# The first mixture of an early-fusion kernel: expert units in pairs on TensorE, and DVE's small work in blocks

## What was changed

On PE a step goes in four quarters v with two units each: spread of unit 2v-1, first layers of 2v and 2v+1, spread of 2v, small work, second layers of 2v-2 and 2v-1, small work. The last spread and the last two second layers of a step move into the next step's first quarter. The small work stands between the spread and the second layers or behind the second layers. `turn_back` of chunk 0 moves into its own step (v=3).

On DVE a step goes in four blocks k: weigh 2k-1, small work, weigh 2k, small work. Before weigh 4 there are `add_chunk` of the group before and four calls of the routing chain, before weigh 6 both halves of the weights; behind weighs 2 and 4 five and six calls, behind weigh 6 `add_chunk` of chunk 0. The norms of the last step come one or two after weighs 0, 2, 4 and 6.

On ACT two gelus stand together, and the evacuations follow them.

The number of instructions does not change, and no arithmetic does.

```diff
@@ -523,42 +523,45 @@
                 mm.then_inc(S("my_mm"), 1)
 
             def step(g, par, ahead, far):
-                for u in range(U):
-                    hidden(g, par, u)
-                    if u == 1 and ahead is not None:
+                for v in range(U // 2):
+                    if v:
+                        spread(g, par, 2 * v - 1)
+                    elif late(g, 1):
+                        spread(g - 1, 1 - par, U - 1)
+                    hidden(g, par, 2 * v)
+                    hidden(g, par, 2 * v + 1)
+                    spread(g, par, 2 * v)
+                    if v == 0 and ahead is not None:
+                        pe.wait_ge(S("mz_ready"), ahead + 1)
+                        turn(pe, "m", ahead, 1 - par, 0)
+                    if v == 1 and ahead is not None:
+                        logits(pe, "m", ahead, 1 - par)
+                    if v == 3:
+                        if late(g, 1):
+                            pe.wait_ge(S("mh_added"), 2 * g)
+                        turn_back(pe, "m", g, 0)
+                    for u in (2 * v - 2, 2 * v - 1):
+                        if u >= 0:
+                            outputs(g, par, u)
+                        elif late(g, 1):
+                            outputs(g - 1, 1 - par, U + u)
+                    if v == 0 and ahead is not None:
                         pe.wait_ge(S("mzt_ready"), 2 * ahead + 1)
                         turn(pe, "m", ahead, 1 - par, 1)
-                    if u >= LAG:
-                        outputs(g, par, u - LAG)
-                    elif late(g, 1):
-                        outputs(g - 1, 1 - par, U + u - LAG)
-                    spread(g, par, u)
-                    if u == 7 and ahead is not None:
-                        if late(g, 1):
-                            pe.wait_ge(S("mh_added"), 2 * g)
-                        else:
-                            pe.wait_ge(S("mlg_used"), ahead + 1)
-                        turn_comb(pe, "m", ahead)
-                    if u == 0 and ahead is not None:
-                        pe.wait_ge(S("mz_ready"), ahead + 1)
-                        turn(pe, "m", ahead, 1 - par, 0)
-                    if u == 1 and ahead is not None:
-                        logits(pe, "m", ahead, 1 - par)
-                    if u == 3 and late(g, 1):
+                    if v == 1 and late(g, 1):
                         if ahead is not None:
                             pe.wait_ge(S("mlg_used"), ahead + 1)
-                        turn_back(pe, "m", g - 1, 0)
-                    if u == 5 and late(g, 1):
-                        pe.wait_ge(S("mh_added"), 2 * g - 1)
                         turn_back(pe, "m", g - 1, 1)
+                    if v == 3 and ahead is not None:
+                        pe.wait_ge(S("mh_added"), 2 * g + 1)
+                        turn_comb(pe, "m", ahead)
 
             pe.wait_ge(S("attn_free"), 1)
             first_pe(pe, "m")
             steps(pe, step)
-            for u in range(U - LAG, U):
-                outputs(NG - 1, 0, u)
-            pe.wait_ge(S("mh_added"), 2 * NG - 2)
-            turn_back(pe, "m", NG - 1, 0)
+            spread(NG - 1, (NG - 1) % 2, U - 1)
+            for u in (U - 2, U - 1):
+                outputs(NG - 1, (NG - 1) % 2, u)
             pe.wait_ge(S("mh_added"), 2 * NG - 1)
             turn_back(pe, "m", NG - 1, 1)
 
@@ -953,37 +956,46 @@
                 v.tensor_tensor(hc[:, u % 4], hact[:, u % 4], ps[:, 4:6, 0:TW], ALU.mult).then_inc(S("mhc_ready"), 1)
 
             def step(g, par, ahead, far):
-                top = top_two(v, "m", ahead) if ahead is not None else None
-                wgt = weights(v, "m", ahead) if ahead is not None else None
-                for u in range(U):
-                    weigh(g, u)
-                    if u == 0 and g == 0:
+                top = top_two(v, "m", ahead) if ahead is not None else iter(())
+                wgt = weights(v, "m", ahead) if ahead is not None else iter(())
+                for k in range(U // 2):
+                    if k:
+                        weigh(g, 2 * k - 1)
+                    elif late(g, 1):
+                        weigh(g - 1, U - 1)
+                    if k == 0 and g == 0:
                         moe_sum_v(v, "m", NG - 1, (NG - 1) % 2)
-                    if top is not None:
-                        for _ in range((0, 2, 4, 0, 6)[u] if u < 5 else 0):
+                    if k == 2 and g == 0:
+                        moe_var_v(v, "m", NG - 1, (NG - 1) % 2)
+                    if k == 2 and late(g, 1):
+                        add_chunk(v, "m", g - 1, 1)
+                    if k == 2:
+                        for _ in range(4):
                             next(top, None)
-                    if u == 3 and g == 0:
-                        moe_var_v(v, "m", NG - 1, (NG - 1) % 2)
-                    if u == 3 and late(g, 1):
-                        add_chunk(v, "m", g - 1, 0)
-                    if wgt is not None and u in (5, 6):
-                        next(wgt)
-                    if u == 5 and late(g, 1):
-                        add_chunk(v, "m", g - 1, 1)
-                    if u == 0 and ahead is None:
+                    if k == 3:
+                        next(wgt, None)
+                        next(wgt, None)
+                    weigh(g, 2 * k)
+                    for _ in range((0, 5, 6, 0)[k]):
+                        next(top, None)
+                    if k == 3:
+                        add_chunk(v, "m", g, 0)
+                    if k == 0 and ahead is None:
                         v.wait_ge(S("mh_added"), 4)
                         v.wait_ge(S("mhz_added"), NG)
                         v.wait_ge(S("mtp_ready"), 2 * NG)
                         norms = next_norms_v(v, "r")
-                    if ahead is None and u < 6:
-                        next(norms)
+                    if ahead is None:
+                        next(norms, None)
+                        if k:
+                            next(norms, None)
 
             for _ in top_two(v, "m", 0):
                 pass
             for _ in weights(v, "m", 0):
                 pass
             steps(v, step)
-            add_chunk(v, "m", NG - 1, 0)
+            weigh(NG - 1, U - 1)
             add_chunk(v, "m", NG - 1, 1)
 
         def mix2_v(v):
@@ -1196,23 +1208,25 @@
                 s.activation(hact[:, u % 4], ps[:, b:b + 2, 0:TW], ACT.Gelu, bias=fb1[:, e:e + 1]).then_inc(S("mh_act"), 1)
 
             def step(g, par, ahead, far):
-                for u in range(U):
-                    act(g, u)
-                    if ahead is not None and u in (0, 1):
-                        evac_z(s, "m", ahead, 1 - par, u)
-                    if u == 2 and late(g, 1):
+                for k in range(U // 2):
+                    act(g, 2 * k)
+                    act(g, 2 * k + 1)
+                    if k == 0 and ahead is not None:
+                        evac_z(s, "m", ahead, 1 - par, 0)
+                    if k == 0 and late(g, 1):
                         evac_out(s, "m", U, g - 1, 1)
-                    if u == 2 and g == 0:
+                    if k == 0 and ahead is not None:
+                        evac_z(s, "m", ahead, 1 - par, 1)
+                    if k == 1 and g == 0:
                         ln_scalar(s, "m", NG - 1, (NG - 1) % 2)
-                    if u == 5 and ahead is not None:
-                        tanh_s(s, "m", ahead)
-                    if u == 6:
+                    if k == 2:
                         evac_out(s, "m", U, g, 0)
-                    if u == 7 and ahead is not None:
+                        if ahead is not None:
+                            tanh_s(s, "m", ahead)
+                    if k == 3 and ahead is not None:
                         evac_comb(s, "m", ahead, 1 - par)
-                    if ahead is None:
-                        if u in (1, 3):
-                            ln_scalar(s, "r", u // 2, u // 2)
+                    if ahead is None and k in (1, 2):
+                        ln_scalar(s, "r", k - 1, k - 1)
 
             first_s(s, "m")
             steps(s, step)
```

## What the kernel has to compute

```python
h = h + _L0_ffn_ref(_layernorm(h), router_w, w1, b1, w2, b2)

logits = tokens @ router_w.T
rw, re = top_k(softmax(logits), 2)
rw = rw / maximum(rw.sum(-1), 1e-12)
combine = zeros((N, 8)).at[arange(N)[:, None], re].set(rw)
out = tokens
for e in range(8):
    hid = gelu(tokens @ w1[e] + b1[e])
    out = out + combine[:, e:e + 1] * (hid @ w2[e] + b2[e])
```

## Baseline

| | us |
|---|---|
| three runs | 1216.99, 1211.69, 1213.42 |
| median | 1213.42 |
| the profiled execution | 1214.38 |
| its span | 1212.6 |
| PE busy in the span | 1085.8 (90%) |
| DVE busy | 723.8 (60%) |
| ACT busy | 435.3 (36%) |
| POOL busy | 254.4 (21%) |

### One profiled run, no edit

One profiled execution on the slowest core, in us unless ns is written; L12 is line 12 of the kernel. 1 busy time (PEld: TensorE's weight loads), 2 busy tenths in 40 slices (PEclk: granted clock), 3 DMA queues, 4 the chain that ended last, 5 costly groups with the idle time before them and its releaser, 6 DMA issues.

```text
span 1212.6 us, 15669 instructions
## 1 busy us (share of the span) xinstructions
PE 1085.8 (90%) x5961; PEld 611.9 (50%) x5961; DVE 723.8 (60%) x1423; ACT 435.3 (36%) x640; POOL 254.4 (21%) x173
## 2 busy tenths in 40 slices
PE   2699967699999699999997999997899999999997
PEld 0234455467676444444443777775444444444443
DVE  1899698634444556666665888885555444454441
ACT  1010145133333244444443333221344454444443
POOL 1000043153444420000002444444111111111100
PEclk9799989799999889999998999996799999999999
DMA  9865030000000000000000000000000002000201
GB/s 185 196 145 113 0 82 1 2 2 1 1 1 1 26 1 1 1 1 1 1 1 0 27 27 27 28 14 1 1 1 1 1 1 52 2 1 1 53 1 36
DMA packets 34602, 31.39 MB, mean 26 GB/s; under 512 B 29216, under 2 KB 30880, under 8 KB 32736
## 3 DMA queue, kind: packets, MB, share of 16 engines
q1 hardware_dynamic: 34032, 29.74, 10.9%
q10 hardware_dynamic: 432, 0.59, 0.2%
q0 software_dynamic: 64, 0.07, 0.0%
HBM read 25.53 MB, written 4.82 MB: 25 GB/s over the span
## 4 chain that ended last, share of the span: by engine, by line
PE 71%; DVE 18%; issue 3%; POOL 3%; ACT 3%; DMA 1%; ACTq 0%; SPq 0%; DVEq 0%; POOLq 0%
PE ps L582 11%; PE ps L591 10%; PE ps L310 9%; PE ps L1483 7%; PE ps L503 5%; PE ps L522 5%; PE ps L574 3%; PE ps L321 3%; PE ps L461 3%; PE ps L296 3%; PE ps L513 2%; POOL rot L1318 2%; PE ps L452 2%; DVE rA L1045 2%; DVE ln_var L359 2%
## 5 line engine op out<-in xcount | busy, mean ns | idle before, releaser
L403 POOL TENSOR_TENSOR ln_rs<-ln_ve,nhalf 128x12 f32<-128x12 f32 x44 | 100.7, 2289 | 448.4 <-DVE ln_ve L360 235.6
L1229 ACT ACTIVATE hc<-ps 128x768 f32<-128x768 f32 x176 | 133.3, 808 | 167.9 <-PE ps L582 167.8
L997 DVE SCALAR_TENSOR_TENSOR zc<-ztm,ps 128x384 f32<-128x384 f32 x176 | 89.7, 551 | 153.2 <-PE ps L574 153.2
L582 PE MATMUL ps<-zc,gw1x 64*128 64x384 f32 x704 | 139.7, 516 | 0.0
L591 PE MATMUL ps<-hc,gw 128*64 128x384 f32 x704 | 132.7, 499 | 0.0
L953 DVE TENSOR_TENSOR hc<-hact,ps 128x768 f32<-128x768 f32 x88 | 83.9, 953 | 68.0 <-PE ps L513 48.4
L1196 ACT ACTIVATE hact<-ps,fb 128x768 f32<-128x768 f32 x88 | 79.3, 901 | 79.6 <-PE ps L503 79.4
L1483 PE MATMUL ps<-ring,ident 128*128 128x512 f32 x224 | 98.7, 601 | 5.9 <-DVE ring L1579 2.5
L831 DVE TENSOR_TENSOR zs<-sig,ps 128x768 f32<-128x768 f32 x44 | 42.0, 955 | 97.2 <-PE ps L310 97.2
L582 PEld LDWEIGHTS ps<-zc,gw1x 64*128 64x128 f32 x704 | 61.6, 189 | 46.0 <-issue 22.9
L503 PE MATMUL ps<-ztm,fw 64*128 64x384 f32 x352 | 78.3, 523 | 0.0
(11 more groups left out here) (216 smaller groups left out, 1758.9 us busy)
## 6 DMA issues: line engine op xcount, KB each, us to landing
rows<-in_x_rows_dram SPq DMA_DIRECT2D x24, 528.0 KB, 11.6
tabc<-in_tables_dram SPq DMA_DIRECT2D x11, 384.0 KB, 3.1
out_dram<-hid SPq DMA_DIRECT2D x8, 384.0 KB, 5.0
xch<-in_x_dram SPq DMA_DIRECT2D x2, 1024.0 KB, 10.5
lnbuf<-in_x_dram SPq DMA_DIRECT2D x2, 1024.0 KB, 21.3
wdyn<-dynamic_weights SPq DMA_DIRECT2D x8, 144.0 KB, 3.2
out_dram<-hid SPq DMA_DIRECT2D x4, 256.0 KB, 3.7
gw<-in_L_ffn_W_dram SPq DMA_DIRECT2D x3, 256.0 KB, 4.2
```

The lines of the kernel that those rows point to most:

```text
L403: p.tensor_tensor(ln_rs[:, par], ln_ve[:, par], nhalf[:, :], ALU.pow).then_inc(S(ph + "rs_ready"), 1)
L582: mm = pe.matmul(ps[:, 2 * (u % 2) + h, 0:TW], gw1x[half[h], P * e:P * e + P], zc[half[h], u % 4, :], start=True, stop=True)
L997: v.scalar_tensor_tensor(zc[:, u % 4, :], ztm[:, par, u // 8, :], 1.0, ps[:, 4 + u % 2, 0:TW], ALU.add, ALU.mult).then_inc(S("xzc_ready"), 1)
L1229: s.activation(hc[:, u % 4], ps[:, b:b + 2, 0:TW], ACT.Relu).then_inc(S("xh_act"), 1)
```

## Forecast, written ahead of the run

PE was taken to bound steady steps; shape grouping less DVE's stalls gives -12.1 us over nine steps, +1.2 in step 10, +0.7 in step 0: -10.2 from 1213.42, 1203.2 us. Own range 1198 to 1209, whole range 1189 to 1216.

## On the chip

Faster: a run takes 0.63% less time than it did.

The changed kernel takes 1206.79 us (median of 7 runs, 1202.82 to 1207.72), the kernel before 1215.82 us in the same comparison (7 runs, 1211.69 to 1217.03). The ratio is 0.9937 with a 95% interval of 0.992 to 0.9954: 0.5 to 0.8% faster, 5.6 to 9.7 us of 1215.8. The profiled execution after has a span of 1205.5 us, 7.1 less than before.

A forecast was written before the change was run, and what follows sets the result against it.

The forecast's parts named there:

- PE's sum: PE's four quarters of a steady step in the first mixture: 17.37 us, 2.82 less than 20.19.
- the spread behind two first layers: On PE, priced like the reverse order, without a change of shape: 0.26 us; a full change would add 0.8 per step.
- DVE's give-back: PE stalls per steady step: 0.92 us for weigh 4 in v=2, 0.55 for add_chunk of chunk 0 in v=3.
- The sign of being wrong, ACT as releaser: The prediction called itself wrong if ACT became the releaser of the weighs; no size given.
- the walk: Steady step followed spread by spread on PE and DVE from its odd opening spread: ends at 18.84 us, 1.35 less.
- Step 1: First mixture, counted among nine steps gaining 1.35 us each, with its slow clock left as it was.
- Step 0: First step of the mixture: sum's and variance's blocks in front of weighs on DVE, +0.7 us, between -1 and +2.
- Step 10: Last step of the mixture: norms between weighs on DVE, 24.25 us for 23.05, +1.2, between 0 and +4.
- Rival 1: DVE's blocks hide after all: steady step 17.37 us, whole kernel 1189.9 us; chance 0.14.
- Rival 2: DVE gives back all, both stalls twice as long: step 20.31 us, whole kernel 1216.4 us; chance 0.13.
- Rival 3: New stalls slow the clock in every step, 1.96 us each: whole kernel 1220.8 us; chance 0.08.
- Rival 4: Grouping by shape saves nothing, PE keeps 20.19 us a step: whole kernel 1225.2 us; chance 0.05.

## Looking back

### Why the prediction was right, point by point

The time, 1206.79, lies in the forecast's own range, and the mechanism is the one forecast. The gain was sized too large, 10.2 for the 7.7 of the ratio and the 6.7 of the two profiles. The errors are these; that step 1's goes against the others', and that the two inside a steady step cancel in part, is luck.

- **PE's sum, 17.37 us, measured 17.93.** The term that was too small is the spread behind two first layers: 0.26 in the forecast (0.28, less 0.11 for an entry, plus 0.09 for an exit), 0.37 to 0.38 in each of the four quarters, so +0.45 per step: the saving of 0.11 is not there. The prediction had named this case as the one that no row shows and bounded it at +0.8; it took the low end. Two second layers came out as priced (1.44). Two first layers took 1.27 in v=1 and v=3, as priced (1.28), but 1.36 to 1.39 in v=0 and v=2; that is +0.2, against -0.1 of smaller terms. That a change of shape costs time the moved logits show alone (0.23 for two).
- **DVE's give-back, 0.92+0.55 = 1.47, measured 0.68+0.46 = 1.14.** Places, releasers and the 0.06 after the weigh are as forecast. (The sign of being wrong, ACT as releaser, shows at one weigh per step, which waits 0.60 for a gelu in v=1; PE has other work there, and before there was one such weigh too.) By the first point PE's second layers end 0.53 later than in the walk (13.44 for 12.91 after the step's begin), weigh 4 only 0.29 later, so there was less to wait.
- Both together: 18.84 forecast, 19.07 measured.
- **Step 1.** The forecast left the slow clock of before in it. After, step 1 ran at 1.00 and gained 1.7 more than counted. Of the eight profiles behind the change, seven show step 1 at 1.00; the eighth, with the links laid out otherwise, lost the clock behind a wait of 3.16.
- **Step 0, +0.7 forecast with a bound of +2, measured +2.25.** Two things were not in the forecast. One is the clock, which stayed at the lower level for 6.4 us before and 9.7 after; with 4.3 us of it, in the run with the logits moved, step 0 grew by only 0.77. So a part of the +2.25 is the clock of that execution; how much is open. The other is POOL: the prediction saw the block on DVE, but took the 1.51 of the earlier trace rows as a plain wait for a weigh. POOL's two long instructions lay on DVE's routing before and do so after, 1.5 us later in the step, and PE's last three waits of step 0 grow from 0.54, 1.51 and 0.51 to 1.21, 1.04 and 1.46. Moving the variance away gave 3.3.
- **Step 10, +1.2 forecast, measured +2.97.** DVE's wait for the square was in the walk (a third block behind an evacuation); that PE's wait of 2.58 would let the clock fall in the last 8 us was not. Square first gave 3.3.
- **The rivals.** Rival 1 (blocks hide): no, both waits are there; but laid out otherwise they can be hidden, 17.93. Rival 2 (all given back): no, though the loop does pass every link on (1.17 for four). Rival 3 (clock in every step): no, 1.00 in every steady step, even with 1.77 of waiting. Rival 4 (shapes cost nothing): no, 0.23.

What stays open: why the clock rose 4.6 us after the first matmul of the mixture in one execution and 9.7 after it in another, and what the 0.35 in every third step is.

### What to carry to other kernels

When PE's order is regrouped, walk every single-buffered loop that it shares with another engine with the starts of the rows, and price the other engine's small work by where it stands, not by its sum: here 13 us of DVE work in a 19 us step stopped PE at two places, because other pieces of it stood ahead of the instruction that PE waits for. Put such pieces behind that instruction, or where PE has other work. Look at the first and last round by themselves, and at the clock in them; here they moved by as much as two or three steady steps gained.

### What the runs showed of the hardware

- A change of tile shape on PE cost about 0.11 us here: 0.23 for two more, in nine steps alike. The edit that shows it also splits a pair of first layers; no run tells these two apart.
- The granted clock stayed at 1.00 with PE waits of 0.61 and 0.39, and of 1.77, in every step, and after waits of 1.21, 1.04 and 1.46 within 8 us of step 0 of the changed kernel. It fell to the lower level behind waits of 2.58 and 3.16, behind one of 2.38 in step 0 of the run with eight links in front of weigh 4, and before the change behind 1.51 with 0.54 ahead of it and 0.51 behind the earlier trace rows. Why 1.51 was enough there and 1.77 was not here, no run shows.
- At the start of the mixture, after some 7 us without matmuls, the lower level lasted until 434.9 us in the changed kernel (first matmul at 425.2) and until 428.5 with the variance late (first at 423.9). The stretch of 1 us in which it rose, in the view of the earlier trace rows, first of the changed kernel, then with the variance late:

```profile
434.00:435.00 1.00, 1.00 (x6) 0.28 (x2) 0.00 (x0) 0.62 (x2) 0.00 (x0) 0.54 0.00 0
```

```profile
428.00:429.00 1.00, 0.73 (x3) 0.39 (x3) 0.93 (x1) 0.82 (x2) 0.00 (x0) 0.73 0.00 0
```

PE's instructions up to spread 3 are the same in both programs, and that stretch took 12.92 and 10.97 us: single executions of these kernels can differ by 2 us from this alone. Of the eight profiles behind the change, three rose early (4.3 to 4.6 us after the first matmul) and five late (9.3 to 9.7).
